# Router products in two groups, one-bit mixture's gates by half, and the scan's driving product in place of B's spread

**Profiler page.** The page is one execution under the profiler, slowest core; times in us unless marked ns, Lnnn a source line. Parts: engine busy times, 40 slices in busy tenths (PEclk is TensorE's granted clock), DMA queues, the critical chain, the costliest instruction groups (busy, mean ns, idle before and its releaser), DMA issues.

```text
span 1005.3 us, 17413 instructions
## 1 busy us (share of the span) xinstructions
PE 940.8 (94%) x6716; PEld 707.2 (70%) x6716; DVE 609.0 (61%) x1276; ACT 486.7 (48%) x1117; POOL 347.4 (35%) x439
## 2 busy tenths in 40 slices
PE   7998999999889899999999989999998989999999
PEld 4556889975576789984433337777768976678998
DVE  7877735378877652231999986544666477953222
ACT  2664434447526554444656534434434447733443
POOL 4842399745226200010566853222120026410000
PEclk9999999999999999999999999999999999999999
DMA  5600011000010011103000001000000000001011
GB/s 121 204 23 12 1 44 42 31 22 1 2 43 1 12 43 43 32 1 126 1 0 0 1 0 44 1 1 2 1 1 1 2 1 2 2 11 35 30 43 32
DMA packets 32181, 25.49 MB, mean 25 GB/s; under 512 B 3612, under 2 KB 28385, under 8 KB 31844
## 3 DMA queue, kind: packets, MB, share of 16 engines
q1 hardware_dynamic: 32099, 24.39, 8.1%
HBM read 23.85 MB, written 0.52 MB: 24 GB/s over the span
## 4 chain that ended last, share of the span: by engine, by line
PE 66%; DVE 24%; issue 4%; POOL 3%; ACT 2%; POOLq 0%; DVEq 0%; ACTq 0%
PE banks L902 20%; PE banks L877 14%; DVE work L1491 7%; DVE banks L1483 4%; PE banks L368 4%; PE banks L359 3%; PE banks L1703 3%; PE banks L1695 3%; DVE work L533 2%; PE banks L391 2%; PE banks L1717 2%; PE banks L1754 2%; PE banks L41 2%; PE banks L1742 2%; DVE work L525 2%
## 5 line engine op out<-in xcount | busy, mean ns | idle before, releaser
L956 ACT ACTIVATE work<-banks,keep 128x512 f32<-128x512 f32 x236 | 157.0, 688 | 180.4 <-PE banks L877 180.1
L902 PEld LDWEIGHTS banks<-keep,work 128*128 128x128 f32 x1888 | 222.3, 193 | 6.2 <-ACT work L956 0.7
L902 PE MATMUL banks<-keep,work 128*128 128x128 f32 x1888 | 224.2, 276 | 0.6 <-ACT work L956 0.6
L1039 DVE SCALAR_TENSOR_TENSOR keep<-banks,keep 128x128 f32<-128x128 f32 x256 | 72.4, 344 | 181.1 <-PE banks L902 180.4
L877 PE MATMUL banks<-rounded 128*128 128x512 f32 x672 | 174.2, 406 | 1.8 <-DVE rounded L1008 1.0
L877 PEld LDWEIGHTS banks<-rounded 128*128 128x128 f32 x672 | 123.5, 192 | 28.9 <-issue 3.1
L700 ACT ACTIVATE work<-banks,work 128x128 f32<-128x128 f32 (+1 forms) x448 | 121.7, 387 | 31.7 <-DVE work L525 30.0
L150 POOL TENSOR_TENSOR keep<-keep 128x4 f32<-128x4 f32 x26 | 26.7, 1029 | 235.2 <-DVE keep L129 217.2
L1557 POOL TENSOR_TENSOR work<-work,keep 128x1024 f32<-128x1024 f32 x31 | 73.5, 2370 | 68.2 <-DVE work L1491 68.2
L525 DVE TENSOR_REDUCE work<-banks 128x8 f32<-128x1024 f32 (+1 forms) x64 | 69.0, 1078 | 32.1 <-PE banks L359 29.0
L1491 DVE TENSOR_TENSOR_SCAN work<-work,banks 128x1024 f32<-128x1024 f32 x32 | 73.2, 2287 | 1.6 <-ACT work L1453 0.5
(11 more groups left out here) (280 smaller groups left out, 1384.4 us busy)
## 6 DMA issues: line engine op xcount, KB each, us to landing
keep<-in_L_ffn_w_dram SPq DMA_DIRECT2D x32, 256.0 KB, 3.0
keep<-in_L_ffn_W_dram SPq DMA_DIRECT2D x16, 256.0 KB, 2.9
keep<-in_L_xattn_Wkv_dram SPq DMA_DIRECT2D x1, 2048.0 KB, 9.7
keep<-in_L_ffn_expert_w_dram SPq DMA_DIRECT2D x8, 128.0 KB, 2.4
keep<-in_L_ffn_expert_w_dram SPq DMA_DIRECT2D x1, 1024.0 KB, 7.7
keep<-in_L_attn_conv_w_dram SPq DMA_DIRECT2D x1, 1024.0 KB, 8.3
keep<-in_ctx_dram SPq DMA_DIRECT2D x1, 960.0 KB, 7.8
keep<-in_x_dram SPq DMA_DIRECT2D x2, 256.0 KB, 3.2
```

The lines of the kernel that those rows point to most:

```text
L902: m = pe.matmul(k.ps[:, self.bank(n, j), j * P:(j + 1) * P], k.hT[n % 2][:, c, j * P:(j + 1) * P], w2[c], start=c == 0 and self.kind != "d ...
L956: act.activation(k.hT[n % 2][:, c, :], k.ps[:, c, :], self.func, bias=bias, scale=scale)\
L1039: ins = dve.scalar_tensor_tensor(acc[:, t, :], k.ps[:, self.bank(n, j), j * P:(j + 1) * P], k.w[:, 8 * t + e:8 * t + e + 1], acc[:, t, :], ...
```

**Old kernel.**

| | us |
|---|---|
| median of 3 executions | 1010.19 |
| lowest, highest | 1007.58, 1011.75 |
| the profiled execution | 1007.45 |
| its span, first to last instruction | 1005.3 |

**Reference program.**

```python
deltaA = jnp.exp(jnp.einsum('bld,dn->bldn', delta, A))
deltaB_u = jnp.einsum('bld,bln,bld->bldn', delta, Bm, u)
def step(s, inp):
    dA_t, dBu_t, C_t = inp
    s = dA_t * s + dBu_t
    y_t = jnp.einsum('bdn,bn->bd', s, C_t)
    return (s, y_t)
```

**Modification.** The router products come in two groups of four: in "relu" and "gate" the second group stands behind the next `layer1`; in "gelu" both stand where the eight stood. In "bit" the first group comes ahead of the first `layer1`, the second behind the transposition of half 1 and five spins, in bank 7; ranks and gates are made per half (`bit_ranks`, `bit_gates`), with an exponential for each half; the ten spins ahead of `layer2` of item 3 go, and three of the seven at the start. In the scan the multiplication writes its product over the spread B, in banks 0 and 1 for even steps and 6 and 7 for odd ones; it no longer waits for the scan of the step before, and `spread_b` of step s waits for the scan of step s-2 in place of the multiplication of step s-1.

```diff
@@ Experts.tensor
+        if self.kind == "bit":
+            self.route_logits(pe, 0)
         self.layer1(pe, 0)
...
             if n == self.second_at:
                 self.turn.tensor_half(pe, 1)
-                if self.routed:
-                    self.route_logits(pe)
+                if self.kind == "bit":
+                    spin(k, pe, 2, 5)
+                    self.route_logits(pe, 1)
+                elif self.routed:
+                    self.route_logits(pe, 0)
+                if self.kind == "gelu":
+                    self.route_logits(pe, 1)
...
             if n + 1 < self.items:
                 self.layer1(pe, n + 1)
+                if n == self.second_at and self.kind in ("relu", "gate"):
+                    self.route_logits(pe, 1)
...
-    def route_logits(self, pe):
+    def route_logits(self, pe, h):
...
-        for t in range(B):
-            pe.wait_ge(*self.turn.xT_ready.upto(t // 4 + 1))
-            m = pe.matmul(k.ps[:, 6, 16 * t:16 * t + R], k.xnT[:, t * P:(t + 1) * P], k.router[self.kind],
+        bank = 6 + h if self.kind == "bit" else 6
+        pe.wait_ge(*self.turn.xT_ready.upto(h + 1))
+        for t in range(4 * h, 4 * h + 4):
+            m = pe.matmul(k.ps[:, bank, 16 * t:16 * t + R], k.xnT[:, t * P:(t + 1) * P], k.router[self.kind],
...
@@ Experts.layer2
-        if self.kind == "bit" and n == 3:
-            spin(k, pe, 7, 10)
@@ Experts.scalar
             if n == self.second_at + 1:
                 self.turn.scalar_half(act, 1)
+                if self.kind == "bit":
+                    self.exponentials(act, 0, k.logit[:, 0:4, :])
...
             self.hidden(act, n)
...
-            if n == 3 and self.kind == "bit":
-                self.exponentials(act, 0, k.logit)
+            if n == 4 and self.kind == "bit":
+                self.exponentials(act, 1, k.logit[:, 4:8, :])
@@ Experts.vector_start
         self.norm.normal(dve, 1)
+        if self.kind == "bit":
+            self.bit_ranks(dve, 0)
         self.split_x(dve, 1)
         if self.kind == "bit":
             self.add(dve, 0, self.k.x)
-        if self.routed:
+            self.bit_gates(dve, 0)
+        elif self.routed:
             self.route(dve)
@@ Experts.vector
         for n in range(self.items):
+            if n == 3 and self.kind == "bit":
+                self.bit_ranks(dve, 1)
             if n or self.kind != "bit":
                 self.add(dve, n, k.x)
+            if n == 3 and self.kind == "bit":
+                self.bit_gates(dve, 1)
@@ Experts.route
-        dve.wait_ge(*self.router_done.upto(1))
+        dve.wait_ge(*self.router_done.upto(2))
...
+    def bit_ranks(self, dve, h):
+        k, c, q = self.k, self.k.dchain, slice(4 * h, 4 * h + 4)
+        L, peak, more, same = k.logit[:, q, :], k.peak[:, q], k.more[:, q, :, :], k.same[:, q, :, :]
+        dve.wait_ge(*self.router_done.upto(h + 1))
...
+        c.link(dve.tensor_tensor(L, G, bcast(k.router_b["bit"], 1, 4), ALU.add))
+        c.link(dve.tensor_reduce(peak, L, AX.X, ALU.max))
+        c.link(dve.tensor_tensor(L, L, bcast(peak, 2, 8), ALU.subtract))
+        c.link(dve.tensor_scalar(L, L, -104.0, None, ALU.max))
+        mine, other = bcast(L, 3, 8), bcast(L, 2, 8)
+        c.step(dve.tensor_tensor(more, other, mine, ALU.is_gt))
+        c.link(dve.tensor_tensor(same, other, mine, ALU.is_equal))
+        c.link(dve.tensor_tensor(same, same, bcast(k.lower, 1, 4), ALU.mult))
+        c.link(dve.tensor_tensor(more, more, same, ALU.add))
+        dve.tensor_reduce(k.rank[:, q, :], more, AX.X, ALU.add).then_inc(self.l_ready.sem, 1)
+    def bit_gates(self, dve, h):
...
+        dve.wait_ge(*self.e_ready.upto(h + 1))
+        c.link(dve.tensor_scalar(W, k.rank[:, q, :], 1.0, None, ALU.is_lt))
+        c.link(dve.tensor_reduce(peak, L, AX.X, ALU.add))
+        c.link(dve.reciprocal(peak, peak))
+        c.link(dve.tensor_tensor(W, W, bcast(peak, 2, 8), ALU.mult))
@@ Mamba.spread_b
-        if s:
-            pe.wait_ge(*self.dbu_done.upto(s))
+        if s >= 2:
+            pe.wait_ge(*self.scanned.upto(s - 1))
         for h in range(2):
-            m = pe.matmul(k.ps[:, h, :], self.row(s % self.N), k.bc[:, h * HALF:(h + 1) * HALF], start=True, stop=True)
+            m = pe.matmul(k.ps[:, 6 * (s % 2) + h, :], self.row(s % self.N), k.bc[:, h * HALF:(h + 1) * HALF], start=True, stop=True)
@@ Mamba.vector
             dve.wait_ge(*self.b_done.upto(s + 1))
-            if s:
-                dve.wait_ge(*self.scanned.upto(s))
-            dve.tensor_tensor(k.dbu, k.ps[:, 0:2, :].rearrange("p a n -> p (a n)"), k.du[:, s // self.N, :], ALU.mult)\
-                .then_inc(self.dbu_done.sem, 1)
+            dbu = k.ps[:, 6 * (s % 2):6 * (s % 2) + 2, :].rearrange("p a n -> p (a n)")
+            dve.tensor_tensor(dbu, dbu, k.du[:, s // self.N, :], ALU.mult).then_inc(self.dbu_done.sem, 1)
...
-            dve.tensor_tensor_scan(k.s[s % 2], k.dA[s % 2].rearrange("p b t -> p (b t)"), k.dbu,
+            dve.tensor_tensor_scan(k.s[s % 2], k.dA[s % 2].rearrange("p b t -> p (b t)"), dbu,
@@ decoder, tensor stream
             t11.tensor_half(pe, 0)
-            spin(k, pe, 0, 7)
+            spin(k, pe, 0, 4)
             l2_ffn.tensor(pe, beside=packed_first)
```

More of the change, by code:

```diff
@@ L755, in __init__ @@
         if self.routed:
-            self.router_done = sig["ff_router_done"].take(1)
+            self.router_done = sig["ff_router_done"].take(2)
         if kind != "bit":
@@ L769, in __init__ @@
         if kind in ("gelu", "gate", "bit"):
-            self.l_ready = sig["ff_l_ready"].take(2 if kind == "gelu" else 1)
-            self.e_ready = sig["ff_e_ready"].take(2 if kind == "gelu" else 1)
+            self.l_ready = sig["ff_l_ready"].take(1 if kind == "gate" else 2)
+            self.e_ready = sig["ff_e_ready"].take(1 if kind == "gate" else 2)
     def index(self, e, h):
@@ L1097, in route @@
         last.then_inc(self.l_ready.sem, 1)
-        r = 1 if self.kind == "gelu" else 0
-        exponentials(r)
-        c.link(dve.tensor_scalar(W, k.rank[:, :, :], 2.0 if self.kind == "gelu" else 1.0, None, ALU.is_lt))
-        if self.kind == "gelu":
-            c.link(dve.tensor_tensor(L, L, W, ALU.mult))
+        exponentials(1)
+        c.link(dve.tensor_scalar(W, k.rank[:, :, :], 2.0, None, ALU.is_lt))
+        c.link(dve.tensor_tensor(L, L, W, ALU.mult))
         c.link(dve.tensor_reduce(k.peak[:, :], L, AX.X, ALU.add))
@@ L1104, in route @@
         c.link(dve.reciprocal(k.peak[:, :], k.peak[:, :]))
-        if self.kind == "gelu":
-            dve.tensor_tensor(W, L, bcast(k.peak[:, :], 2, 8), ALU.mult).then_inc(self.w_ready.sem, 1)
-            dve.wait_ge(*self.w_ready.upto(1))
-        else:
-            c.link(dve.tensor_tensor(W, W, bcast(k.peak[:, :], 2, 8), ALU.mult))
+        dve.tensor_tensor(W, L, bcast(k.peak[:, :], 2, 8), ALU.mult).then_inc(self.w_ready.sem, 1)
+        dve.wait_ge(*self.w_ready.upto(1))
+    def bit_ranks(self, dve, h):
+        k, c, q = self.k, self.k.dchain, slice(4 * h, 4 * h + 4)
+        L, peak, more, same = k.logit[:, q, :], k.peak[:, q], k.more[:, q, :, :], k.same[:, q, :, :]
+        dve.wait_ge(*self.router_done.upto(h + 1))
+        G = k.ps[:, 6 + h, 0:16 * B].rearrange("s (t r) -> s t r", r=16)[:, q, 0:8]
+        c.link(dve.tensor_tensor(L, G, bcast(k.router_b["bit"], 1, 4), ALU.add))
[8 more added lines that the diff above has]
+        dve.tensor_reduce(k.rank[:, q, :], more, AX.X, ALU.add).then_inc(self.l_ready.sem, 1)
@@ new lines, in bit_gates @@
+    def bit_gates(self, dve, h):
+        k, c, q = self.k, self.k.dchain, slice(4 * h, 4 * h + 4)
+        L, peak = k.logit[:, q, :], k.peak[:, q]
+        W = k.w[:, :].rearrange("s (t e) -> s t e", e=8)[:, q, :]
+        dve.wait_ge(*self.e_ready.upto(h + 1))
[3 more added lines that the diff above has]
+        c.link(dve.tensor_tensor(W, W, bcast(peak, 2, 8), ALU.mult))
@@ L2442, in decoder @@
         k.dA = [k.u[:, c, :].rearrange("p (b t) -> p b t", t=S) for c in range(2)]
-        k.yg, k.dbu = k.du, k.ps[:, 6:8, :].rearrange("p a n -> p (a n)")
+        k.yg = k.du
         k.s, k.sC = [s2[:, c, :] for c in range(2)], [k_sC[:, c, :] for c in range(2)]
```

**After the run.** The edit saved 0.54% of the run time.

| | before | after |
|---|---|---|
| median of 5 executions, us | 1009.9 | 1002.86 |
| lowest, highest | 1007.55, 1011.75 | 1000.89, 1008.5 |
| the profiled execution | 1007.45 | 1003.97 |
| its span | 1005.3 | 1002.1 |

The ratio after to before is 0.9946, 95% interval 0.9924 to 0.9969: 3.1 to 7.7 us faster; the two medians lie 7.0 apart. The forecast was 1002.2. That the total came out is not yet proof of the terms, so the four stages are read one by one.

What follows compares the result with a forecast made beforehand. The prediction took TensorE, busy 94% of the span, as the bound, with VectorE bounding the scan. Its terms, -5.4 - 1.6 + 1.0 - 2.0 = -8.0 us on the median 1010.19, gave 1002.2, range 998.0 to 1005.6.

Steps and rivals of the forecast that it cites:

- Part 1: Scan: without VectorE's wait for its own recurrence, 0.18 us gained per step over 30 steps, 5.4 us.
- rival (a): Scan: the multiplication does not get ahead of the recurrence; gain 3.0 us or nothing, 1004.6 or 1007.6; chance 0.10.
- rival (d): Scan: the in-place multiplication takes turns reading and writing the same banks, up to 33.9 us in all, 1036; chance 0.04.
- Part 2: "relu" router: with two groups the clock stays up and the layer takes 2.62 instead of 4.18; 1.6 us gained.
- Part 3: "gate" router: the second group stands behind the layer in TensorE's path; 1.0 us lost, the clock's fall stays.
- Part 4: "bit": ranks made per half let the second layers start earlier; 2.0 us gained, lower bound 0, top 3.6.
- Rival (c): "bit": ScalarE becomes the bound, two more table loads (2.6 us) eat the gain: 1004.2; chance 0.06.
- Rival (b): "relu" behind the halves or start of "bit": clock's fall moves; 1.6 us gone (1003.8) or further 1.6 lost (1005.4); chance 0.12.

Runs made afterwards that it cites:

- e2: Kernel after with VectorE's wait for its own scan of the step before put back, product still in place; profiled execution 1007.78 us, scan stage 113.5.
- r1: Kernel before, unchanged, profiled once more; profiled execution 1008.97 us.
- f3: Kernel before with six more spins at the start; median 1007.04 us, ratio 0.9968.
- e1: Kernel before with the scan's part of the change alone; 1003.28 us against 1011.78 beside it, ratio 0.9927.
- e4: Kernel after with the one-bit mixture put back as it was before; profiled execution 1008.03 us, that mixture 52.72.
- e3: Kernel after with gate's eight router products together again behind the transposition; 1001.23 us, ratio 0.99.
- e5: Kernel after with eleven more spins in TensorE's idle stretch at the start; median 999.19 us, ratio 0.9899.
- f4: Kernel after, unchanged, timed again; 1001.94 us against 1010.05 for the kernel before, ratio 0.9902.
- f2: Kernel after with six more spins at the start; median 998.65 us, ratio 0.989.
- e8: Kernel after with the one-bit mixture's second ranks ahead of VectorE's add of item 2; profiled execution 1005.35 us, that mixture 49.75.

**Why the prediction was right.**

The total held, but in part by luck: one term was 1.0 too small, another counted 1.6 that mostly isn't there, and the two partly cancel. That the median came within 0.7 of the forecast is more luck, since five executions of the kernel after spread over 7.6.

**Part 1, the scan: right in mechanism, too small.** It said 5.4; it is 6.4. The step that was mis-sized is "with its duration still 1.23". The overlap is exactly as read from step 16: e2 starts the multiplication 0.105 after the recurrence's end, the kernel after 0.083 before it, 0.19 per step. But started there the multiplication takes 1.208 instead of 1.232 (medians of 32), and the recurrence follows it at the same 0.035: 0.21 in each of 30 steps. Step 16 gained nothing, as predicted. So rival (a) fell (107.1 against 113.5 with one wait the only difference, e2), and rival (d) too: the place of the product costs 0.00 (e2). The Trainium skill's "VectorE: DVE Perf Modes", section "The DRAIN you can't avoid", has the next operation wait for an empty pipeline. It found no gain where semaphores between copies were left out. It also says that a next operation that is not held back starts earlier. This pair agrees with that last statement and not with the two before it.

**Part 2, "relu": the term was wrong as a gain to expect.** In the recorded pair it is 1.62, as predicted, and the clock is the reason. But the prediction's own sentence "where the clock had not fallen, 0" is the usual case: eight products together took 98.77 in r1, f3 and e1, two groups 98.71. The step that failed took a fall of the clock in one execution for a property of the code. The doubt stood in the text ("such products can bring the clock down, and need not"), with "gelu" as the row that shows it; it went into a rival of 0.12 where it should have cut the term. That the router products bring the clock down at all is not shown: f3 has eight together in "relu" and in "gate" with no fall behind either, in "bit" a fall follows the eight in before, r1 and f3 and none does in e1 and e4, and falls come where no router product is (297 to 307).

**Part 3, "gate": right**, 1.0 predicted; 0.84 from e3 to after, 1.06 from before to after, 0.93 without a fall (f3 to e5). Over all profiles with a fall of like length two groups take 103.80 to 104.13, eight together 103.00 to 103.22. The layer starts 2.20 after the first router product, as before, and what the second group had filled is idle, 1.17 instead of 0.16. The fall stayed in most profiles, but it is no fixture either: f3 and e5 have none there, and f4's is twice as long, with gate at 105.38.

**Part 4, "bit": right**, 2.0 predicted, 2.1 (f3 to f2), 2.2 (e4) and 2.3 (before to after) measured. The nine operations of the second ranks took 3.01; the 3.05 of the prediction was near, though its own terms (0.88 + 2.10 and eight times 0.03) add up to 3.2. Set against the stage's start, which came 1.96 earlier, the ranks were forecast to end at 777.9 and did at 777.8, `hidden` of item 5 to give its first bank at 780.1 and it was 780.0, layer 2 of item 5 at 781.2 and it was 781.04. e8 confirms the link from the other side. Rival (c) named the right engine, but not the price: of the two table loads around the second exponential, one (775.74) runs while ScalarE waits for the ranks, and the other (778.08) is a link of the chain, which the prediction had counted. With the ranks early (e8) TensorE's idle stretch ahead of item 6 is down to 0.21, both loads included.

**The sum.** What recurs is -6.4 - 2.2 + 0.9 = -7.7; predicted was -8.0; 7.0, 8.1 and 8.4 were measured between medians. Executions with the same mean granted clock agree: beside f4, a clock of 0.990 goes with 1008.85 to 1009.11 before and 1001.25 to 1002.69 after, 6.2 to 7.9 apart. Putting the sum on the median rather than on the profiled execution was right for a reason that the prediction did not have: that execution had no fall at the start, and seven of the nine profiled without the spins have one. Rival (b) named the effect, a fall that moves, but looked for it in the changed places.

**What to carry to other kernels.**

Before a slow clock in one profile is priced as a cost of the code, profile the kernel a second time: a fall that moves is a cost of the execution, and only a difference that two profiles share belongs into the sum. Where two long VectorE instructions follow each other and one waits for the other only because of a buffer, a second buffer can be worth more than the gap shown: here the gap was 0.105, and 0.21 per step was gained, since the multiplication then started before the recurrence had ended. And small products that are taken off one place should go where TensorE waits anyway: behind gate's layer they cost 0.9, their whole time.

**What the runs showed that was not expected.**

An idle stretch of 1.66 us at the start, followed by eight one-column products, went with a granted clock of 0.50 for anything between nothing and 14 us, in kernels with the same code there: none (before, e2), 3 to 4 us (r1, f4), 10 (e3), nearly 14 (after, e1, e4, e8). During those 14 us TensorE shows as busy 1.00 in most stretches (1.00 from 39 to 40). Six spins in the idle stretch brought 3.0 us between the medians in the kernel before (1.7 to 4.7 by the ratio) for no other change; the 3.3 in the kernel after are not clear of the spread. In the longest runs of e5 and f2 (1005.41 and 1002.95) the mean granted clock was 0.986 and 0.988, against 0.997 and 0.998 in their profiled ones; so it fell for longer there, but whether at the start or elsewhere was not profiled.

A VectorE multiplication that reads and writes the same PSUM banks took 1.23 for 128x1024, the same as from one pair of banks to another.
